# A three-layer interaction network on one core: the direct half of layer 1 read out of PSUM by VectorE at the start of its turn

## The chip, the core and the metric

The kernel runs on one core of a Trainium2 chip. The metric is the device time of one execution in microseconds (us), as the median of several runs. Engine names are those of the profile: PE is TensorE (PEld its weight loads), ACT is ScalarE, DVE is VectorE, POOL is GpSimd, SP is SyncE, which here only issues transfers.

## The reference

```python
for w, b in ((w0, b0), (w1, b1), (w2, b2)):          # prev = x at first
    wr = w.reshape(o, h, m)                          # o = 128, m = 40, h = 40, 64, 64
    out = jnp.einsum('bhd,bmd,ohm->bod', prev, x, wr) + b[None, :, None]
    out = jax.nn.relu(out)
    prev = out[:, :64]
    direct.append(out[:, 64:])
y = jnp.concatenate(direct, axis=1).sum(-1) @ wl.T   # b = 512, d = 16
```

Each layer multiplies every row of `prev` with every row of `x` elementwise, and contracts those products with a weight matrix. The first 64 outputs go on to the next layer; the other 64 (the direct half) are only summed over d and weighted at the end.

## The kernel before

The 512 x 16 = 8192 columns (b, d) are cut into 16 chunks of 512. For one chunk, layer 0 makes 7 tiles of products in `z0` (four pieces on DVE, `product0`), PE sums them with the weights into `acc0` (`sums0`), and ACT reads `acc0` out: `side_a0` and `side_b0` write relu of the first 64 rows twice over into two PSUM tiles `prev0_0` and `prev0_1` (the second in four instructions of 32 rows, L455), and `direct0` writes the other 64 rows to `direct01` in SBUF. Layer 1 takes `prev0` times the fields of x in 10 pieces of two tiles each (`product1`, L302, 128x1024). A piece is either whole (PE multiplies it in plain fp32, L605) or is split: ACT copies its high part (`high_part`, called `hi`, L437), POOL subtracts to get the low part (`low_part`, L420), and PE makes three products in fp32r for each tile (L607 to L609). All pieces of chunks 2 to 14 are split; of chunk 15 pieces 0, 1, 3, 5, 7 and 9 are whole. The sums land in `acc1`, which ACT reads out as it does `acc0`: `side_a1` (L448, L449), `side_b1` (four of L455) and `direct1` (L462). Layer 2 has 20 tiles in four pieces (`product2`, L302, 128x3072 twice and 128x2048 twice), PE sums them in `acc2` (`sums2`, L629), and only a direct half is read out (`evacuate2`, L507). DVE sums the direct halves over d (`sum01`, L340; `sum2`, L347).

The order of the work is written out by hand: `turn(c)` exists on DVE, ACT and PE, and runs for c = 0 to 16. Turn c works on three chunks at once: layer 2 of chunk c (and the last two pieces of chunk c-1, "late"), layer 1 of chunk c+1, layer 0 of chunk c+2. In short:

- DVE: the two late pieces of layer 2 (`p2_late(2)`, `p2_late(3)`), pieces 0 to 3 of layer 1 (`p1`), then `p2(0)`, `p1(4)`, `p1(5)`, `p2(1)`, layer 0's pieces and `p1(6)` to `p1(9)` with the sums over d between them.
- ACT: `hi(0)`, `side_a1(c)`, `hi(1)`, `direct1(c)`, `side_b1(c)` in two halves with `hi(2)` between them, `hi(3)`, `evacuate2(c-1)`, the copy of the next chunk of x to PSUM, `hi(4)` to `hi(9)`, and the read-out of `acc0` for chunk c+2.
- PE: the two late pieces of layer 2, `s1(0)`, `s1(1)`, `s2(0)`, `s1(2)`, `s1(3)`, layer 0 between `s1(3)` and `s1(6)`, `s1(6)` to `s1(9)`, `s2(1)`.

So the last piece of layer 1 of chunk c, `s1(9)`, is summed by PE near the end of its turn c-1; `s2(1)` follows it, and then PE's turn c begins. `s1(0)` of turn c overwrites `acc1`, and so waits until ACT has read out the chunk before (`prev1_made[1]`, counted by the last of the four L455).

Four waits matter around the read-out of `acc1`:

```python
act.wait_ge(z1_made, n + 1)                    # hi(s): its piece of product1
act.wait_ge(z1_used, SPLITS * (q + 1))         # side_a1(q): all ten pieces summed
act.wait_ge(z2_made, PIECES * (q - 1) + 3)     # side_a1(q): p2_late(2) has read prev1_0
act.wait_ge(z2_made, PIECES * q)               # side_b1(q, 0): p2_late(3) has read prev1_1
```

SP issues all loads in the order of its own loop; its waits are for DVE's products (a buffer of fields or of shifted rows is free when they are made). Each engine carries out its instructions in order.

Of the kernel before, what the change touches and what calls it, by code (L numbers as in the profile page):

```python
# [7 lines left out]
O = 128  # L8
H = O // 2
Q = H // 2  # L10
CHUNK = 512
CHUNKS = N // CHUNK
# [25 lines left out]
SPLITS = T1 // SPLIT  # L38
# [21 lines left out]
def cin_kernel(nc, xs, xf, w0a, w0b, w1, w2, bias, wl, out):  # L60
    fp32 = mybir.dt.float32
    fp32r = mybir.dt.float32r
    ALU = mybir.AluOpType
# [4 lines left out]
    with ctx:  # L68
# [14 lines left out]
        bias_sb = sb("bias_sb", [128, 3])  # L83
# [13 lines left out]
        direct01 = sb("direct01", [128, CHUNK])  # L97
# [10 lines left out]
        acc1 = pb("acc1", [128, CHUNK])  # L108
# [48 lines left out]
        def place(q, s):  # L157

            if q >= BY_PARTS:
                return s // SIDE, SPLIT * (s % SIDE)  # L160
            first = PARTS[1][0] // SPLIT
            if s < 2 * first:
                return s // first, SPLIT * (s % first)
            s, rest = s - 2 * first, SIDE - first
            return s // rest, SPLIT * (first + s % rest)
# [117 lines left out]
        @block.vector  # L283
        def _(dve):
            def product0(q, k):

                a, b = pair(k)
                if k == 0:
                    dve.wait_ge(own_in_psum, q + 1)
                dve.wait_ge(shifted_here[k], 16 * len(ROWS0) * (q + 1))  # L290
                if q >= 1:
                    dve.wait_ge(z0_used, PAIRS * (q - 1) + k + 1)
                nc.vector.tensor_tensor(  # L293
                    z0[0:P0, a * CHUNK:b * CHUNK].rearrange("p (t n) -> p t n", n=CHUNK),
                    own_ps[:, None, :].to_broadcast([P0, b - a, CHUNK]),
                    shifted[0:P0, a * CHUNK:b * CHUNK].rearrange("p (t n) -> p t n", n=CHUNK),
                    ALU.mult).then_inc(z0_made, 1)

            def product(z, prev, q, a, b):

                slot, at = fields(q, a)
                return nc.vector.tensor_tensor(  # L302
                    z.rearrange("p (t n) -> p t n", n=CHUNK),
                    prev[:, None, :].to_broadcast([128, b - a, CHUNK]),
                    slot[:, at * CHUNK:(at + b - a) * CHUNK].rearrange("p (t n) -> p t n", n=CHUNK), ALU.mult)

            def product1(q, s):

                n = SPLITS * q + s
                r, t = place(q, s)  # L310
                if t == 0:
                    dve.wait_ge(prev0_made[r], q + 1)
                if r == 0:
                    fields_ready(dve, q, int(t >= PARTS[1][0]))
                if n >= RING1:
                    if whole(n - RING1):
                        dve.wait_ge(z1_used, n - RING1 + 1)
                    else:
                        dve.wait_ge(z1_lo_made, parted(n - RING1))
                product(z1[:, n % RING1, :], prev0[r], q, t, t + SPLIT).then_inc(z1_made, 1)  # L320

            def product2(q, g):

                n = PIECES * q + g
                r, (a, b) = group(g)
                if g < 2:
                    dve.wait_ge(prev1_made[r], q + 1)
                if n == PIECES * LAST:
                    dve.wait_ge(z0_used, PAIRS * CHUNKS)
                elif n >= RING2:  # L330
                    dve.wait_ge(z2_used, n - RING2 + (n < PIECES * LAST))
                z, at = slot2(n)
                product(z[:, at:at + (b - a) * CHUNK], prev1[r], q, a, b).then_inc(z2_made, 1)

            def sum01(c):

                dve.wait_ge(direct0_out, min(c + 2, CHUNKS))
                if c >= 0:
                    dve.wait_ge(direct1_out, c + 1)
                nc.vector.tensor_reduce(feat01[:, (c + 1) * CB:(c + 2) * CB],  # L340
                                        direct01[:, :].rearrange("p (b d) -> p b d", d=D),
                                        AX, ALU.add).then_inc(feat01_done, 1)

            def sum2(q):

                dve.wait_ge(direct2_out, q + 1)
                nc.vector.tensor_reduce(feat2[:, q * (CB // 2):(q + 1) * (CB // 2)],  # L347
                                        direct2[:, :].rearrange("p (b d) -> p b d", d=D),
                                        AX, ALU.add).then_inc(feat2_done, 1)

            def turn(c):
                def p0(k):
                    if 0 <= c + 2 < CHUNKS:
                        product0(c + 2, k)

                def p1(s):
                    if 0 <= c + 1 < CHUNKS:
                        product1(c + 1, s)

                def p2(g):  # L360
                    if 0 <= c < CHUNKS:
                        product2(c, g)

                def p2_late(g):
                    if 0 <= c - 1 < CHUNKS:
                        product2(c - 1, g)

                p2_late(2)
                p2_late(3)
                p1(0)  # L370
                p1(1)
                p1(2)
                p1(3)
                p2(0)
                p1(4)
                p1(5)
                p2(1)
                p0(0)
                p0(1)
                p1(6)  # L380
                if c < CHUNKS:
                    sum01(c)
                if 0 <= c - 1 < CHUNKS:
                    sum2(c - 1)
                p1(7)
                p0(2)
                p1(8)
                p0(3)
                p1(9)

            nc.vector.memset(direct01[:, :], 0.0).then_inc(zeros_made, 1)
            for k in range(PAIRS):
                a, b = pair(k)
                dve.wait_ge(w0_here[k], 32)
                nc.vector.tensor_tensor(w0_sb[:, a * O:b * O], w0_sb[:, a * O:b * O], w0b_raw[:, a * O:b * O],
                                        ALU.add).then_inc(w0_summed, 1)
                product0(0, k)
            for s in range(3):
                product1(0, s)
            sum01(-1)  # L400
            for s in range(3, SPLITS):
                product1(0, s)
            for k in range(PAIRS):
                product0(1, k)
            for c in range(CHUNKS + 1):
                turn(c)
            dve.wait_ge(y_done, 1)
            nc.vector.tensor_copy(y_sb[:, 0:B - CB], y_most).then_inc(y_copied, 1)
            dve.wait_ge(y_done, 2)
            nc.vector.tensor_copy(y_sb[:, B - CB:B], y_last).then_inc(y_copied, 1)  # L410
# [20 lines left out]
        def _(act):  # L431
# [28 lines left out]
            def direct(layer, acc, direct_out):  # L460

                nc.scalar.activation(direct01[H * layer:H * (layer + 1), :], acc[H:O, :], RELU,  # L462
                                     bias=bias_sb[H:O, layer:layer + 1]).then_inc(direct_out, 1)
# [26 lines left out]
                    act.wait_ge(z2_made, PIECES * (q - 1) + 3)  # L490
                side_a(1, acc1, prev1, prev1_made)

            def direct1(q):
                act.wait_ge(feat01_done, q + 1)
                direct(1, acc1, direct1_out)

            def side_b1(q, quadrant):
                if quadrant == 0 and q >= 1:
                    act.wait_ge(z2_made, PIECES * q)
# [10 lines left out]
            def turn(c):  # L510
                def hi(s):
                    n = SPLITS * (c + 1) + s
                    if 0 <= c + 1 < CHUNKS and not whole(n):
                        high_part(n)

                hi(0)
                if 0 <= c < CHUNKS:
                    side_a1(c)
                hi(1)
                if 0 <= c < CHUNKS:  # L520
                    direct1(c)
                    side_b1(c, 0)
                    side_b1(c, 1)
                hi(2)
                if 0 <= c < CHUNKS:
                    side_b1(c, 2)
                    side_b1(c, 3)
                hi(3)
                if 0 <= c - 1 < CHUNKS:
                    evacuate2(c - 1)  # L530
                if 0 <= c + 2 < CHUNKS:
                    own_to_psum(c + 2)
                hi(4)
                hi(5)
                hi(6)
                hi(7)
                hi(8)
                hi(9)
                if 0 <= c + 2 < CHUNKS:
                    evacuate0(c + 2)  # L540
# [27 lines left out]
        def _(pe):  # L568
# [14 lines left out]
            def sums1(q, s):  # L583
# [2 lines left out]
                slot = n % RING1  # L586
                if s == 0 and q >= 1:
                    pe.wait_ge(prev1_made[1], q)
                r, t0 = place(q, s)
                if q == 0 and t0 in (a for a, _ in PARTS):  # L590
                    h = int(t0 > 0)
# [156 lines left out]
```

## Time and profile before

| | |
|---|---|
| median of 3 runs | 526.21 us (524.18 to 527.08) |
| the profiled execution | 524.82 us, of which the span of the core's instructions is 523.0 us |
| PE busy | 492.0 us, 94% of the span |
| DVE busy | 441.8 us, 84% |
| POOL busy | 336.3 us, 64% |
| ACT busy | 307.9 us, 59% |
| mean granted PE clock | 0.984 of full speed |
| DMA | 76.67 MB, mean 147 GB/s |

The profiled execution lies 1.4 us under the median and 1.8 us over its own span. The chain that ended last is 55% PE and 25% ACT. Clock figures are shares of the full 2.4 GHz: 1.00 is that level, 0.50 is the other, 1.2 GHz.

### The profile page before, as it was taken

Reading aid. Unit: us, or ns where it says so; the run is one execution under the profiler, and the core shown is the slowest. Engines: PE = TensorE matmul, PEld = TensorE weight load, DVE = VectorE, ACT = ScalarE, POOL = GpSimd, SP = SyncE. Lnnn points to the kernel's source line nnn. Section 1 sums busy time; section 2 is a strip of 40 time slices with the busy share of each in tenths; the row PEclk is TensorE's granted clock in tenths of the full one; section 3 lists DMA queues with packets and bytes.
Section 4 is the critical chain, followed back from the end, with each engine's and each line's share of the span. In section 5 each row is a group of like instructions: output and inputs, shape, how many; then the busy total and the mean of one; then the engine's idle time right before and its main releaser. Section 6 shows DMA issues by size and latency. Waiting matters only on the chain.

```text
span 523.0 us, 6693 instructions
## 1 busy us (share of the span) xinstructions
PE 492.0 (94%) x2454; PEld 308.2 (59%) x2454; DVE 441.8 (84%) x328; ACT 307.9 (59%) x398; POOL 336.3 (64%) x145
## 2 busy tenths in 40 slices
PE   6797399999999999999999999999999999999998
PEld 2343156666666666666666666666666666666564
DVE  2393599998989898998979899898979899897885
ACT  1322538567494857659394766849385675938230
POOL 0012058869869696978969686986968697793310
PEclk9799699999999999999999999999999999999999
DMA  8999747380837547191825629093653819130000
GB/s 203 242 252 233 220 136 218 111 241 15 235 102 199 154 134 219 46 251 57 248 105 162 190 84 269 2 244 109 191 162 124 228 35 253 65 122 0 1 1 0
DMA packets 24668, 76.67 MB, mean 147 GB/s; under 512 B 4347, under 2 KB 6332, under 8 KB 22588
## 3 DMA queue, kind: packets, MB, share of 16 engines
q1 hardware_dynamic: 23108, 75.38, 51.8%
q10 hardware_dynamic: 1528, 0.87, 0.8%
q8 instruction: 19, 0.31, 0.3%
q14 instruction: 13, 0.11, 0.1%
HBM read 76.23 MB, written 0.00 MB: 146 GB/s over the span
## 4 chain that ended last, share of the span: by engine, by line
PE 55%; ACT 25%; issue 9%; DMA 5%; SPq 3%; DVE 3%; POOL 0%; DVEq 0%; ACTq 0%
PE acc L578 16%; ACT prev L455 10%; PE acc L629 9%; PE acc L607 9%; PE acc L609 8%; PE acc L608 8%; ACT z_hi L437 8%; PE acc L605 5%; ACT prev L448 3%; DMA w_sb<-w 3%; DMA fields<-xf 2%; DVE z L302 2%; ACT direct L462 2%; ACT prev L449 2%; SPq L224 1%
## 5 line engine op out<-in xcount | busy, mean ns | idle before, releaser
L302 DVE TENSOR_TENSOR z<-prev,fields 128x1024 f32<-128x1024 f32 (+2 forms) x224 | 364.4, 1674 | 61.8 <-PE acc L629 32.1
L420 POOL TENSOR_TENSOR z_lo<-z,z_hi 128x1024 fp32r<-128x1024 f32 x140 | 330.4, 2393 | 126.3 <-ACT z_hi L437 126.3
L437 ACT CAST z_hi<-z 128x1024 fp32r<-128x1024 f32 x140 | 146.1, 1044 | 129.1 <-DVE z L302 106.9
L629 PE MATMUL acc<-z,w_sb 128*64 128x256 f32 x1280 | 145.1, 382 | 0.3 <-DVE z L302 0.3
L607 PE MATMUL acc<-z_hi,w_hi 128*128 128x512 f32 x280 | 130.4, 466 | 9.6 <-ACT prev L455 9.4
L629 PEld LDWEIGHTS acc<-z,w_sb 128*64 128x64 f32 x1280 | 89.1, 137 | 54.7 <-issue 12.0
L578 PE MATMUL acc<-z,w_sb 120*128 120x512 f32 x224 | 106.7, 607 | 4.5 <-DVE z L293 4.5
L609 PE MATMUL acc<-z_hi,w_lo 128*128 128x512 f32 x280 | 110.4, 394 | 0.0
L608 PE MATMUL acc<-z_lo,w_hi 128*128 128x512 f32 x280 | 110.2, 394 | 0.0
L455 ACT ACTIVATE prev<-acc,bias_sb 32x512 f32<-32x512 f32 x128 | 82.5, 644 | 2.2
L607 PEld LDWEIGHTS acc<-z_hi,w_hi 128*128 128x128 f32 x280 | 52.7, 188 | 41.6 <-issue 15.7
L293 DVE TENSOR_TENSOR z<-own_ps,shifted 120x1024 f32<-120x1024 f32 x64 | 68.0, 1082 | 3.2 <-DMA shifted<-xs 3.1
L578 PEld LDWEIGHTS acc<-z,w_sb 120*128 120x128 f32 x224 | 43.1, 194 | 44.9 <-issue 41.4
L608 PEld LDWEIGHTS acc<-z_lo,w_hi 128*128 128x128 f32 x280 | 52.9, 189 | 19.4 <-issue 10.3
L609 PEld LDWEIGHTS acc<-z_hi,w_lo 128*128 128x128 f32 x280 | 52.7, 188 | 11.7
L448 ACT ACTIVATE prev<-acc,bias_sb 64x512 f32<-64x512 f32 x32 | 20.7, 648 | 55.7 <-PE acc L578 48.5
L605 PE MATMUL acc<-z,w_raw 128*128 128x512 f32 x80 | 38.0, 623 | 12.9 <-DMA w_sb<-w 11.1
L605 PEld LDWEIGHTS acc<-z,w_raw 128*128 128x128 f32 x80 | 15.6, 200 | 32.1 <-issue 19.5
L424 POOL TENSOR_TENSOR w_lo<-w_raw,w_hi 128x2560 fp32r<-128x2560 f32 x1 | 5.6, 5624 | 36.4 <-ACT w_hi L562 36.4
L462 ACT ACTIVATE direct<-acc,bias_sb 64x512 f32<-64x512 f32 x32 | 21.9, 684 | 0.8
L449 ACT ACTIVATE prev<-acc,bias_sb 64x512 f32<-64x512 f32 x32 | 20.9, 652 | 0.4
L444 ACT COPY own_ps<-own 120x512 f32<-120x512 f32 x16 | 9.5, 591 | 8.9 <-DMA own<-xs 8.6
(33 smaller groups left out, 49.8 us busy)
## 6 DMA issues: line engine op xcount, KB each, us to landing
shifted<-xs SPq DMA_DIRECT2D x48, 384.0 KB
fields<-xf SPq DMA_DIRECT2D x32, 512.0 KB, 5.1
fields<-xf SPq DMA_DIRECT2D x16, 1024.0 KB, 6.2
fields<-xf SPq DMA_DIRECT2D x32, 256.0 KB, 6.6
shifted<-xs SPq DMA_DIRECT2D x48, 96.0 KB
own<-xs SPq DMA_DIRECT2D x16, 192.0 KB
shifted<-xs SPq DMA_DIRECT2D x16, 192.0 KB
own<-xs SPq DMA_DIRECT2D x16, 48.0 KB
```

Source lines behind the costliest of these rows:

```text
L293: nc.vector.tensor_tensor(z0[0:P0, a * CHUNK:b * CHUNK].rearrange("p (t n) -> p t n", n=CHUNK), own_ps[:, None, :].to_broadcast([P0, b - a ...
L302: return nc.vector.tensor_tensor(z.rearrange("p (t n) -> p t n", n=CHUNK), prev[:, None, :].to_broadcast([128, b - a, CHUNK]), slot[:, at ...
L420: nc.gpsimd.tensor_tensor(z1_lo[:, slot, :], z1[:, slot, :], z1_hi[:, slot, :].bitcast(fp32), ALU.subtract).then_inc(z1_lo_made, 1)
L437: nc.scalar.copy(z1_hi[:, n % RING1, :], z1[:, n % RING1, :]).then_inc(z1_hi_made, 1)
L448: nc.scalar.activation(prev[0][0:H, :], acc[0:H, :], RELU, bias=bias_sb[0:H, layer:layer + 1])
L455: last = nc.scalar.activation(prev[1][Q * quadrant:Q * (quadrant + 1), :], acc[src:src + Q, :], RELU, bias=bias_sb[src:src + Q, layer:laye ...
L578: last = nc.tensor.matmul(acc0[:, :], w0_sb[:, t * O:(t + 1) * O], z0[0:P0, t * CHUNK:(t + 1) * CHUNK], start=t == 0, stop=t == T0 - 1)
L605: last = nc.tensor.matmul(acc1[:, :], w1_raw[:, of], z1[:, slot, at], start=first, stop=end)
L607: nc.tensor.matmul(acc1[:, :], w1_hi[:, of], z1_hi[:, slot, at], start=first, stop=False)
L608: nc.tensor.matmul(acc1[:, :], w1_hi[:, of], z1_lo[:, slot, at], start=False, stop=False)
L609: last = nc.tensor.matmul(acc1[:, :], w1_lo[:, of], z1_hi[:, slot, at], start=False, stop=end)
L629: last = nc.tensor.matmul(acc[H * h:H * (h + 1), :], w2_sb[:, j * H:(j + 1) * H], z[:, at:at + HALF], start=g == 0 and t == a, stop=g == P ...
```

## The change

`direct1` moves from ACT to DVE. ACT's instruction (L462, called with `layer` 1) is gone from its place between `hi(1)` and `side_b1`. DVE gets a `tensor_scalar` that adds the bias and takes the maximum with zero, as the first instruction of each turn c from 0 to 15, ahead of the two late pieces. It waits until PE has summed all ten pieces of the chunk. PE's `s1(0)` now also waits for it, since it reads the `acc1` that `s1(0)` overwrites.

```diff
@@ DVE @@
+            def direct1(q):
+                dve.wait_ge(z1_used, SPLITS * (q + 1))
+                dve.wait_ge(small_here, 64)
+                nc.vector.tensor_scalar(direct01[H:O, :], acc1[H:O, :], bias_sb[H:O, 1:2], 0.0,
+                                        ALU.add, ALU.max).then_inc(direct1_out, 1)
+
             def sum01(c):
...
+                if c < CHUNKS:
+                    direct1(c)
                 p2_late(2)
                 p2_late(3)
                 p1(0)
@@ ACT @@
-            def direct1(q):
-                act.wait_ge(feat01_done, q + 1)
-                direct(1, acc1, direct1_out)
...
                 hi(1)
                 if 0 <= c < CHUNKS:
-                    direct1(c)
                     side_b1(c, 0)
                     side_b1(c, 1)
@@ PE @@
                 if s == 0 and q >= 1:
                     pe.wait_ge(prev1_made[1], q)
+                    pe.wait_ge(direct1_out, q)
```

On DVE, at the start of a turn (here turn 1; L338 is the new instruction, the two 128x2048 are the late pieces, the 128x1024 pieces 0 to 3 of layer 1, the 128x3072 is `p2(0)`). Before:

```order
L302 TENSOR_TENSOR z1<-prev0_1,fields1_1 128x1024 [waits z1_lo_made]
L302 TENSOR_TENSOR z2<-prev1_0,fields1_0 128x2048
L302 TENSOR_TENSOR z2<-prev1_1,fields1_0 128x2048 [waits z2_used]
L302 TENSOR_TENSOR z1<-prev0_0,fields0_0 128x1024 [waits z1_lo_made,fields0_0_here,prev0_0_made]
L302 TENSOR_TENSOR z1<-prev0_0,fields0_0 128x1024 [waits z1_lo_made,fields0_0_here] x2
L302 TENSOR_TENSOR z1<-prev0_0,fields1_2 128x1024 [waits z1_lo_made,fields1_2_here]
L302 TENSOR_TENSOR z2<-prev1_0,fields0_1 128x3072 [waits z2_used,prev1_0_made]
```

The same place now:

```order
L302 TENSOR_TENSOR z1<-prev0_1,fields1_1 128x1024 [waits z1_lo_made]
L338 TENSOR_SCALAR direct01<-acc1,bias_sb 64x512 [waits small_here,z1_used]
L302 TENSOR_TENSOR z2<-prev1_0,fields1_0 128x2048
L302 TENSOR_TENSOR z2<-prev1_1,fields1_0 128x2048 [waits z2_used]
L302 TENSOR_TENSOR z1<-prev0_0,fields0_0 128x1024 [waits z1_lo_made,fields0_0_here,prev0_0_made]
L302 TENSOR_TENSOR z1<-prev0_0,fields0_0 128x1024 [waits z1_lo_made,fields0_0_here] x2
L302 TENSOR_TENSOR z1<-prev0_0,fields1_2 128x1024 [waits z1_lo_made,fields1_2_here]
L302 TENSOR_TENSOR z2<-prev1_0,fields0_1 128x3072 [waits z2_used,prev1_0_made]
```

One instruction with a wait on `z1_used` now stands between the last piece of a turn and the two late pieces of the next; nothing else changes its place.

On ACT, at the same turn (L437 is `hi`, L448 and L449 `side_a1`, L455 `side_b1`, L462 `direct1`). Before:

```order
L437 CAST z1_hi<-z1 128x1024 [waits z1_used,z1_made]
L448 ACTIVATE prev1_0<-acc1,bias_sb 64x512 [waits z2_made,z1_used]
L449 ACTIVATE prev1_0<-acc1,bias_sb 64x512
L437 CAST z1_hi<-z1 128x1024 [waits z1_used,z1_made]
L462 ACTIVATE direct01<-acc1,bias_sb 64x512 [waits feat01_done]
L455 ACTIVATE prev1_1<-acc1,bias_sb 32x512 [waits z2_made]
```

Now (the change moves ACT's line numbers by 8):

```order
L445 CAST z1_hi<-z1 128x1024 [waits z1_used,z1_made]
L456 ACTIVATE prev1_0<-acc1,bias_sb 64x512 [waits z2_made,z1_used]
L457 ACTIVATE prev1_0<-acc1,bias_sb 64x512
L445 CAST z1_hi<-z1 128x1024 [waits z1_used,z1_made]
L463 ACTIVATE prev1_1<-acc1,bias_sb 32x512 [waits z2_made]
```

Only the `direct1` is gone; `hi(0)` stays ahead of `side_a1`.

## Rows read from the trace of the kernel before

**Rows 1.** The page: busy time by engine.
```profile
PE 492.0 (94%) x2454; PEld 308.2 (59%) x2454; DVE 441.8 (84%) x328; ACT 307.9 (59%) x398; POOL 336.3 (64%) x145
```

**Rows 2.** Waits: engine line waited for: total us, times, longest.
```profile
PE acc L607 <- ACT prev L455: 9.4, 13, 0.8
```

**Rows 3.** Timeline around turn 5's start, DVE and PE: start, us, instruction, idle before.
```profile
197.98 4.48 DVE L302 TENSOR_TENSOR z<-prev,fields 128x2048 f32<-128x2048 f32 x2
...
202.75 4.62 DVE L302 TENSOR_TENSOR z<-prev,fields 128x1024 f32<-128x1024 f32 x4 [0.29 <-ACT prev L449]
...
206.80 6.26 PE L629 MATMUL acc<-z,w_sb 128*64 128x256 f32 x56
...
209.73 8.88 DVE L302 TENSOR_TENSOR z<-prev,fields 128x3072 f32<-128x3072 f32 x4 [2.36 <-PE acc L629]
...
213.82 0.50 PE L607 MATMUL acc<-z_hi,w_hi 128*128 128x512 f32 x1 [0.76 <-ACT prev L455]
```

**Rows 4.** Timeline of ACT at the same place.
```profile
206.01 1.03 ACT L437 CAST z_hi<-z 128x1024 fp32r<-128x1024 f32 x1
...
207.07 0.65 ACT L448 ACTIVATE prev<-acc,bias_sb 64x512 f32<-64x512 f32 x1
...
208.32 1.03 ACT L437 CAST z_hi<-z 128x1024 fp32r<-128x1024 f32 x1
209.37 0.68 ACT L462 ACTIVATE direct<-acc,bias_sb 64x512 f32<-64x512 f32 x1
...
210.08 1.30 ACT L455 ACTIVATE prev<-acc,bias_sb 32x512 f32<-32x512 f32 x2
```

**Rows 5.** Windows, one turn: us, busy PE, PEld, DVE, ACT, POOL, clock, DMA, GB/s.
```profile
207.07:237.06 29.99, 29.23 (x156) 19.35 (x154) 27.33 (x21) 20.27 (x26) 23.59 (x10) 1.00 0.53 152
```

**Rows 6.** Lines by form: busy us, mean ns, idle before.
```profile
L293 DVE TENSOR_TENSOR z<-own_ps,shifted 120x512 f32<-120x512 f32 x16 | 10.9, 682 | 0.1
L462 ACT ACTIVATE direct<-acc,bias_sb 64x512 f32<-64x512 f32 x32 | 21.9, 684 | 0.8
L391 DVE MEMSET direct<- 128x512 f32 x1 | 0.5, 485 | 0.9 <-PEq L743 0.9
L420 POOL TENSOR_TENSOR z_lo<-z,z_hi 128x1024 fp32r<-128x1024 f32 x140 | 330.4, 2393 | 126.3 <-ACT z_hi L437 126.3
```

**Rows 7.** Timeline of PE where it stood for long, near the start.
```profile
14.12 7.55 PE L578 MATMUL acc<-z,w_sb 120*128 120x512 f32 x10 [3.27 <-DVE z L293]
...
26.02 17.40 PE L605 MATMUL acc<-z,w_raw 128*128 128x512 f32 x40 [1.78 <-DVE z L302]
...
60.57 5.67 PE L605 MATMUL acc<-z,w_raw 128*128 128x512 f32 x8 [11.13 <-DMA w_sb<-w]
```

**Rows 8.** Windows, PE alone: us, busy PE, granted clock, DMA, GB/s.
```profile
13.00:14.00 1.00, 0.00 (x0) 0.68 1.03 219
...
20.00:21.00 1.00, 1.00 (x3) 0.90 1.08 249
...
25.00:26.00 1.00, 0.00 (x0) 1.00 1.15 241
54.00:55.00 1.00, 0.00 (x0) 0.66 1.04 264
...
64.00:65.00 1.00, 1.00 (x3) 0.72 0.38 156
```

**Rows 9.** Timelines of ACT and PE at the start of turn 14.
```profile
476.96 0.65 ACT L448 ACTIVATE prev<-acc,bias_sb 64x512 f32<-64x512 f32 x1 [0.93 <-PE acc L609]
...
483.05 3.70 PE L605 MATMUL acc<-z,w_raw 128*128 128x512 f32 x8
```

**Rows 10.** Timelines of ACT, DVE and PE in the last turns.
```profile
502.66 0.65 ACT L448 ACTIVATE prev<-acc,bias_sb 64x512 f32<-64x512 f32 x1 [5.92 <-PE acc L605]
...
504.00 6.70 DVE L302 TENSOR_TENSOR z<-prev,fields 128x3072 f32<-128x3072 f32 x2 [2.47 <-ACT prev L449]
...
516.08 1.95 PE L629 MATMUL acc<-z,w_sb 128*64 128x256 f32 x16 [0.25 <-DVE z L302]
```

## The prediction
> **What bounds the kernel now.** The busy shares come first: PE is busy 94% of the span, DVE 84%, ACT 59% [rows 1]. The work is periodic, so I then read one turn: 29.99 us, in which PE is busy 29.23, DVE 27.33, ACT 20.27 and POOL 23.59, with the clock at 1.00 [rows 5]. PE bounds the turn; DVE has some 2.7 us to spare, DMA about half. PE's one repeated stop is `s1(0)` behind ACT's last L455: 13 times, 9.4 us in all [rows 2]. The timeline shows where it lies. Call t = 0 the moment at which PE has summed the last piece of layer 1 and ACT starts `side_a1` (207.07). PE goes on with layer 2 for 6.26 us (206.80 to 213.06), then stops for 0.76 us and starts `s1(0)` at 213.82, which is t = 6.75 [rows 3, 4].
>
> The row that decides this case is DVE's. It begins its two late pieces at 197.98, 9.1 us before t = 0, and pieces 0 to 3 of layer 1 at 202.75, 4.3 us before it; only then does it wait, at `p2(0)` [rows 3]. DVE runs ahead of PE by a third of a turn, and everybody else lives on that lead: `hi(0)` (206.01) is done on ACT before `side_a1` is due [rows 4].
>
> **What the change removes.** ACT loses 16 instructions of 0.68 us, 0.71 us from start to start (209.37 to 210.08) [rows 4]. That step is in the chain on which PE's 0.76 us stop hangs. Left alone it would give back 0.71 us in 13 turns, 9.2 us. PE's new wait costs nothing: `direct1` is done long before L455.
>
> **What it adds on DVE.** 16 `tensor_scalar` of 64x512 from PSUM to SBUF. No row shows one. The nearest is DVE's 120x512 product with one PSUM operand, 682 ns; a plain 128x512 fill takes 485, and ACT's own version 684 [rows 6]. I take 0.68 us, with 0.5 and 0.9 as ends. Four instructions of 1.22 us take 4.62 [rows 3], so each overlaps the next by 0.09 us, and 0.59 is added to DVE's turn. In a 29.99 us turn that would fit into the spare time.
>
> **What it moves: the wait.** The new instruction waits for t = 0 and is first in DVE's queue. Everything behind it loses its lead of 9.1 us. From t = 0, DVE now does: `direct1`, next start at 0.59; the two late pieces, 4.48 us less the overlap [rows 3], so `p1(0)` starts at 4.98 and ends at 6.20 (1.22 us each).
>
> ACT is then held behind it. `hi(0)` is ahead of `side_a1` in ACT's queue and needs `p1(0)`. It starts at about 6.23, and `side_a1` 1.06 us later (206.01 to 207.07 [rows 4]), at 7.3 in place of 0. (Its other wait, for `p2_late(2)`, ends at 2.9, and that of `side_b1` for `p2_late(3)` at 5.1; both are covered.) From `side_a1` to PE's `s1(0)` it took 6.75 us; without `direct1` it takes 6.04. `s1(0)` starts at 13.3. So **each full turn is longer by 13.3 - 6.75 = 6.6 us.** PE cannot use the time: behind `s2(1)` and the late pieces, which it ends by about 6.9 (`p2_late(3)` is ready at 5.1, its sums take some 1.8), the next thing in its queue is `s1(0)`.
>
> Does the rest of the turn follow PE? From `s1(0)` to the next t = 0 PE needs 237.06 - 213.82 = 23.24 us, so the turn is 36.6. DVE's work, 27.33 + 0.59 = 27.9 us, ends well before that; its last piece then needs one copy (1.03) and one subtraction (2.39), which gives 31.4, and `s1(9)` starts at about 35.0. POOL's ten subtractions from the end of `hi(0)`, 7.3 + 23.9, give 31.2 [rows 4, 6]. Both have over 3 us of room. The transfers that SP issues wait for DVE's products and shift with them, at half the queues' time; `direct1` issues none, and none is moved past it. I count them at nothing; a transfer for chunk c+2 has a turn to land.
>
> **Turns.** Turns 1 to 13 have this form: 13 x 6.6 = 85.8 us. In turn 0 DVE and PE both stand for other reasons: PE starts `s1(0)` only at 60.57, for a load [rows 7]; I count 0. In turn 14 pieces 0 and 1 are whole, so `side_a1` isn't behind a `hi`. But `hi(2)`, between the halves of `side_b1`, waits for `p1(2)`, which ends at 4.98 + 2 x 1.13 + 1.22 = 8.5; the copy and two L455 (1.07 + 1.30) give 10.9 for `s1(0)`, which stood at 483.05 - 476.96 = 6.1 [rows 9]: 4.8 us. In turn 15 `p2(0)` started 1.34 us after `side_a1`, and DVE's products set the end (PE waits 0.25 us for the last of them) [rows 10]. Now `direct1` and the late pieces come first, and it starts at 4.98: 3.6 us. Together 85.8 + 4.8 + 3.6 = **94.2 us**.
>
> **What the clock adds.** PE now stands from 6.9 to 13.3, 6.4 us, in every turn. The trace shows three stops near the start. After one of 3.27 us (to 14.12) and one of 11.13 us (to 60.57) the granted clock had fallen to 0.50; during one of 1.78 us (to 26.02) it stayed at 1.00 [rows 7, 8]. A stop of 6.4 us lies well inside. After the first, matmuls ran at 1.2 GHz from 14.12 to about 20.2 (the slice 20 to 21 has a mean of 0.90), 6.1 us; after the other from 60.57 to about 64.56 (mean 0.72 in 64 to 65), 4.0 us [rows 8]. At half the clock PE does half the work, so such a start costs 2.0 to 3.05 us; I take the middle, 2.5. PE bounds the turn from `s1(0)` on, so it all counts: 13 x 2.5 = 32.5 us. Turn 14's stop is 4.0 us, nearer to the shortest that brought a fall; I take the lower price, 2.0. Together **34.5 us**.
>
> The Trainium skill, "TensorE: Matmul & The Clock Gate", section "Why this matters for your kernels", speaks against this change: it asks that matmuls not be broken by idle gaps, since the clock drops to half. By that rule the sum is 653.5 us, without it 619.0. The trace agrees with it at two stops of three, the long ones.
>
> **Sum.** 524.8 + 94.2 + 34.5 = 653.5 us for a profiled execution. The median stood 1.4 us above it: **655 us**, +24%.
>
> Bounds. The stop: `direct1` between 0.5 and 0.9 us moves it by -0.2 to +0.2 us a turn, -2.6 to +2.9. Small gaps where DVE picks up again: 0 to 3 us. The clock: 2.0 to 3.05 us a turn, 28 to 42; since two starts are few, I allow 1.5 to 3.4, some 20 to 46. This gives about 637 to 672, and I take **634 to 672**.
>
> **Rivals.**
> - *The clock stays at 1.00.* The stop is as computed, but a single gap in a dense turn isn't enough: the two falls were near the start, and the one after 3.27 us followed sparse work. Against it stands that 6.4 us is twice that. 524.8 + 94.2 + 1.4 = 620 us. Chance 0.07.
> - *The clock stays low for longer.* Behind `s1(1)` comes layer 2 with its 128x256 matmuls; if they didn't bring it back and it took 10 us, each start would cost 5: 524.8 + 94.2 + 13 x 5 + 3 + 1.4 = 688 us. Both starts in the trace were over in 6.1 us. Chance 0.04.
> - *The low parts become the bound.* POOL has 3 to 4 us of room by the sum above. If its subtractions bunch (each also waits for a slot that PE frees late), 2 us more per turn give 655 + 26 = 681 us. It decides once the last low part comes after t = 35. Chance 0.04.
> - *Not slower.* DVE's wait would be free if DVE came to its turn no earlier than PE has summed `s1(9)`; then only ACT's 0.71 us is left, and 13 turns give 526.2 - 9.2 = 517 us. This decides at a lead of 0; with a lead under 4 us one could still come out even, as `p1(0)` and `hi(0)` would be little delayed. The row shows 9.1 us [rows 3]. Chance 0.02.
>
> **Chances.** Forecast 0.83, with its own spread inside 634 to 672; the cases at 620, 681 and 688 lie outside, and so does 517. Taking in one more case would only widen a range that already holds 8 in 10. A measurement of this kernel can tell about 0.5% from no change. Faster by over 0.5%: 0.01; within 0.5%: 0.01; slower: 0.98.
>
> **What the next profile would show.** Right: the late pieces on DVE start behind L338 and just after PE's last L609-type matmul; ACT's `hi(0)` waits for DVE some 6 us into the turn, `side_a1` begins at 7.3 and not at 0; PE has 13 stops of 6 to 6.5 us, released by ACT's last `side_b1`, 83 us or so in all; the turn is 38.5 to 39.7 us; the granted clock shows 0.50 for about 4 to 6 us after each stop; `direct1` on DVE takes about 0.68 us. Wrong: a turn of 36.6 us (clock), a PE stop released by POOL (low parts), late pieces that start before PE has summed `s1(9)` (the wait does not hold), or a stop much shorter than 6 us, which would mean that `hi(0)` does not hold `side_a1`.

## The result and the profile after

The changed kernel takes 648.16 us (median of 4 runs, 644.86 to 650.95), the kernel before in the same comparison 525.19 us. The ratio is 1.234, with a 95% interval of 1.226 to 1.241. The profiled execution took 644.86 us over a span of 643.1 us, 120.0 us more than the profiled one of before. It is the fastest of the four; the median stands 3.3 us above it.

The page's busy times, its clock line, and the waits of the kernel after (engine line waited for: us in total, times, longest):

```profile
PE 523.4 (81%) x2454; PEld 323.9 (50%) x2454; DVE 452.6 (70%) x344; ACT 297.5 (46%) x382; POOL 335.1 (52%) x145
...
PEclk9896997979989798997969989798897979989999
```

```profile
DVE direct L338 <- PE acc L613: 143.4, 14, 11.3
ACT z_hi L445 <- DVE z L302: 128.0, 30, 7.4
...
PE acc L611 <- ACT prev L463: 80.4, 13, 6.2
```

Beside [rows 1, 2]: VectorE's work grew by 10.8 us and ScalarE's fell by 10.4, as the move says. What changed the time is the last line. It is the same wait as before (`s1(0)` for ACT's last part of `side_b1`), 13 times as before, but 80.4 us in place of 9.4. VectorE stands 143.4 us in front of the new instruction. The lines to put beside [rows 3, 4], at the start of a turn, by engine:

```profile
241.75 0.76 DVE L338 TENSOR_SCALAR direct<-acc,bias_sb 64x512 f32<-64x512 f32 x1 [11.21 <-PE acc L613]
242.54 17.80 DVE L302 TENSOR_TENSOR z<-prev,fields 128x2048 f32<-128x2048 f32 x10
```

```profile
248.19 1.05 ACT L445 CAST z_hi<-z 128x1024 fp32r<-128x1024 f32 x1 [7.28 <-DVE z L302]
249.26 0.65 ACT L456 ACTIVATE prev<-acc,bias_sb 64x512 f32<-64x512 f32 x1
...
253.86 1.30 ACT L463 ACTIVATE prev<-acc,bias_sb 32x512 f32<-32x512 f32 x2
```

```profile
247.08 1.95 PE L633 MATMUL acc<-z,w_sb 128*64 128x256 f32 x16 [0.25 <-DVE z L302]
255.22 0.80 PE L611 MATMUL acc<-z_hi,w_hi 128*128 128x512 f32 x1 [6.19 <-ACT prev L463]
255.81 0.63 PE L612 MATMUL acc<-z_lo,w_hi 128*128 128x512 f32 x1
```

Read them from 241.75, t = 0 of the turn. VectorE runs ten products without a pause, so it isn't short of anything but its start. ScalarE's `hi(0)` waits for it until 6.4, and `side_a1` (L456) follows at 7.5, where it stood at 0. PE's `s1(0)` comes at 13.47 in place of 6.75. The matmul at 255.81 shows a second loss: it lasts 0.63 us, and in the kernel before such a one takes 0.39. The clock around this stop (windows, PE alone: us, busy, granted clock, DMA, GB/s):

```profile
252.00:253.00 1.00, 0.00 (x0) 0.82 0.06 16
253.00:254.00 1.00, 0.00 (x0) 0.50 0.00 0
...
258.00:259.00 1.00, 1.00 (x4) 0.50 0.00 0
259.00:260.00 1.00, 1.00 (x4) 0.77 0.00 0
260.00:261.00 1.00, 1.00 (x9) 1.00 0.00 0
```

It is at 1.2 GHz from within 252 to 253, in the stop, to about 259.5, that is for 4.3 us of work after the restart. Two whole turns (windows: us, busy PE, PEld, DVE, ACT, POOL, clock, DMA, GB/s), beside [rows 5]:

```profile
241.75:280.33 38.58, 31.71 (x156) 20.70 (x158) 28.00 (x21) 19.62 (x25) 23.49 (x10) 0.91 0.40 119
280.33:318.36 38.03, 31.16 (x156) 20.27 (x158) 28.00 (x21) 19.62 (x25) 23.53 (x10) 0.91 0.43 122
```

The turn grew from 29.99 to 38.58 and 38.03. `s1(0)` starts in turns 1 and 13 at 100.95 and 563.82; over those 12 turns the mean is 38.57 us, 8.6 us more than before. The stop explains 6.7 of them (13.47 - 6.75); the remaining 1.9 is PE's work at the lower clock.

### The profile page after: what moved, and what is told of

Its sections match the earlier page's. It is cut to its first block, busy times and chain, and to the rows that moved or that the text cites. A ratio compares the mean times of both kernels' runs of the same rounds, so it can differ in the third digit from the quotient of the medians.

```text
span 643.1 us, 6710 instructions
## 1 busy us (share of the span) xinstructions
PE 523.4 (81%) x2454; PEld 323.9 (50%) x2454; DVE 452.6 (70%) x344; ACT 297.5 (46%) x382; POOL 335.1 (52%) x145
## 4 chain that ended last, share of the span: by engine, by line
PE 65%; DVE 12%; ACT 9%; issue 8%; DMA 4%; SPq 3%; POOL 0%; DVEq 0%; ACTq 0%
PE acc L581 13%; PE acc L633 12%; PE acc L611 12%; PE acc L612 11%; PE acc L613 11%; DVE z L302 11%; ACT z_hi L445 4%; PE acc L609 4%; ACT prev L463 3%; DMA w_sb<-w 2%; DMA fields<-xf 2%; ACT prev L457 1%; SPq L200 1%; SPq L224 1%; POOL z_lo L428 0%
## 5 line engine op out<-in xcount | busy, mean ns | idle before, releaser
L611 PE MATMUL acc<-z_hi,w_hi 128*128 128x512 f32 x280 | 141.4, 505 | 80.6 <-ACT prev L463 80.4
L633 PE MATMUL acc<-z,w_sb 128*64 128x256 f32 x1280 | 153.3, 386 | 12.5 <-DVE z L302 12.5
L633 PEld LDWEIGHTS acc<-z,w_sb 128*64 128x64 f32 x1280 | 87.0, 138 | 78.1 <-DVE z L302 26.1
L612 PE MATMUL acc<-z_lo,w_hi 128*128 128x512 f32 x280 | 119.4, 426 | 0.0
L613 PE MATMUL acc<-z_hi,w_lo 128*128 128x512 f32 x280 | 119.0, 425 | 0.0
L338 DVE TENSOR_SCALAR direct<-acc,bias_sb 64x512 f32<-64x512 f32 x16 | 12.1, 756 | 149.5 <-PE acc L613 143.4
L611 PEld LDWEIGHTS acc<-z_hi,w_hi 128*128 128x128 f32 x280 | 58.8, 210 | 114.2 <-ACT prev L463 86.3
L612 PEld LDWEIGHTS acc<-z_lo,w_hi 128*128 128x128 f32 x280 | 59.4, 212 | 21.1 <-issue 10.3
L613 PEld LDWEIGHTS acc<-z_hi,w_lo 128*128 128x128 f32 x280 | 58.5, 209 | 13.8
L456 ACT ACTIVATE prev<-acc,bias_sb 64x512 f32<-64x512 f32 x32 | 20.7, 648 | 63.0 <-PE acc L581 49.5
L432 POOL TENSOR_TENSOR w_lo<-w_raw,w_hi 128x2560 fp32r<-128x2560 f32 x1 | 5.6, 5605 | 37.9 <-ACT w_hi L565 37.9
```

The source lines that it names most:

```text
L611: nc.tensor.matmul(acc1[:, :], w1_hi[:, of], z1_hi[:, slot, at], start=first, stop=False)
L612: nc.tensor.matmul(acc1[:, :], w1_hi[:, of], z1_lo[:, slot, at], start=False, stop=False)
L613: last = nc.tensor.matmul(acc1[:, :], w1_lo[:, of], z1_hi[:, slot, at], start=False, stop=end)
L633: last = nc.tensor.matmul(acc[H * h:H * (h + 1), :], w2_sb[:, j * H:(j + 1) * H], z[:, at:at + HALF], start=g == 0 and t == a, stop=g == P ...
```

## The experiments

### The wait alone

The kernel before, with `direct1` still on ACT, and only the wait added on VectorE:

```diff
@@ DVE turn @@
+                if c < CHUNKS:
+                    dve.wait_ge(z1_used, SPLITS * (c + 1))
                 p2_late(2)
```

> The kernel before, direct1 still on ACT, with nothing added but VectorE's wait for the last piece of layer 1 at the head of its turn. My theory: s1(0) starts about 13.45 us into the turn as in the changed kernel (0.79 us less on VectorE, 0.71 more on ACT); 13 stops of 6.1 to 6.3 us, 640 to 652 us. Rival (the instruction is the cost): within 1% of the kernel before.

Measured: 648.8 us, ratio 1.233 (1.228 to 1.237), the changed kernel's time within its spread. Its waits for VectorE and PE:

```profile
DVE z L302 <- PE acc L611: 155.1, 14, 12.1
PE acc L609 <- ACT prev L457: 90.8, 13, 7.0
```

PE stops 6.99 us in each of 13 turns, 0.8 us longer than in the changed kernel. The stop starts that much sooner, since VectorE has no `direct1` ahead of the late pieces; it ends at about the same place of the turn, since ACT's `direct1` is back in its chain. No instruction moved, and the whole loss is there. The instruction and the engine that carries it out are not the cause.

### The same instruction in VectorE's gap

```diff
@@ DVE turn @@
-                if c < CHUNKS:
-                    direct1(c)
                 p2_late(2)
...
                 p1(3)
+                if c < CHUNKS:
+                    direct1(c)
                 p2(0)
```

> The same instruction on VectorE, but behind piece 3 of layer 1 and ahead of p2(0), where VectorE waited 2.36 us in the kernel before. My theory (the place of the wait costs the time, not the work): the stop of PE at s1(0) shrinks from 0.76 to about 0.05 us in 13 turns, since ACT's chain is 0.71 us shorter and nothing on VectorE is late; 516 us, 1.5 to 2% faster than before. Rival (the work itself is the cost, VectorE at 84% busy cannot take 0.79 us more per turn, or its read of PSUM beside ACT's slows both): 530 us or more.

Measured: 515.7 us, ratio 0.980 (0.977 to 0.983): faster than the kernel before. VectorE around the place (timeline):

```profile
196.09 10.13 DVE L302 TENSOR_TENSOR z<-prev,fields 128x1024 f32<-128x1024 f32 x7
206.25 0.76 DVE L338 TENSOR_SCALAR direct<-acc,bias_sb 64x512 f32<-64x512 f32 x1
208.27 8.88 DVE L302 TENSOR_TENSOR z<-prev,fields 128x3072 f32<-128x3072 f32 x4 [1.26 <-PE acc L633]
```

and one turn of it (windows, columns as above):

```profile
205.51:234.79 29.28, 29.28 (x157) 19.37 (x157) 27.99 (x22) 19.52 (x26) 23.61 (x10) 1.00 0.53 154
```

VectorE comes to `direct1` 0.7 us after PE has summed the last piece (ACT's `side_a1` starts at 205.51), so the wait is already over, and the instruction lies in a pause that it shortens from 2.36 us [rows 3] to 1.26. PE is busy for the whole 29.28 us; its stop of 0.76 us is gone. VectorE has the same 28.0 us of work per turn as in the changed kernel, so that work was never the cost, and neither was VectorE's reading of `acc1` beside ScalarE's.

### Between the late pieces and layer 1

```diff
@@ DVE turn @@
-                if c < CHUNKS:
-                    direct1(c)
                 p2_late(2)
                 p2_late(3)
+                if c < CHUNKS:
+                    direct1(c)
                 p1(0)
```

> The changed kernel with direct1 on VectorE moved two places back, behind the two late pieces and ahead of p1(0). VectorE would come there 4.7 us before PE has summed the last piece. My theory (lost is what VectorE does less ahead of PE, carried on by hi(0)): p1(0) ends at 2.0 of the turn, side_a1 starts at 3.1, s1(0) at 9.15, 2.4 us later than before; turn 32.4 us, 556 us in all with the clock at 1.00; up to 581 us if a stop of 2.9 us still brings the clock down in each turn. Rival (any wait for PE ahead of layer 1 costs the same): 640 to 650 us.

Measured: 572.72 us, ratio 1.091 (1.089 to 1.093), between the 556 and the 581 us expected without and with the clock's fall in each turn. The stop of PE is 2.92 us in all 13 turns, as computed. Two turns of it, PE alone:

```profile
266.85:300.53 33.68, 30.76 (x154) 0.95 0.46 137
300.53:332.80 32.27, 29.35 (x154) 1.00 0.54 143
```

A turn with the clock at 1.00 takes 32.27 us (32.4 expected). Of the 12 turns between the first stop and the last, two were like it and ten took 33.6 to 33.8, 1.5 us more. So the time follows how much of VectorE's lead is taken: a wait where it stood 4.6 us ahead (the end of the late pieces, 202.46, to 207.07 [rows 3]) cost 2.3 us a turn at full clock, and one where it stood 9.1 us ahead cost 6.7.

### Another order on ACT

```diff
@@ ACT turn, on top of the changed kernel @@
-                hi(0)
                 if 0 <= c < CHUNKS:
                     side_a1(c)
-                hi(1)
-                if 0 <= c < CHUNKS:
                     side_b1(c, 0)
                     side_b1(c, 1)
-                hi(2)
+                hi(0)
                 if 0 <= c < CHUNKS:
                     side_b1(c, 2)
                     side_b1(c, 3)
+                hi(1)
+                hi(2)
                 hi(3)
```

> The changed kernel, but ACT reads out acc1 (side_a1 and half of side_b1) ahead of hi(0), the rest of side_b1 ahead of hi(1). My theory (ACT's read-out is held behind hi(0), which waits for VectorE): s1(0) starts at 9.9 us of the turn, when its low part is there, and stops about 1 us more for the next one; turn about 34.2 us at full clock, 585 us in all, or 610 us if the clock still falls in each turn. Rival (the order on ACT plays no part, VectorE's late products alone set the turn): 640 to 650 us as changed.

Measured: 598.65 us, ratio 1.140 (1.135 to 1.146), 50 us less than the changed kernel. PE no longer waits for ACT, but for POOL's low part of piece 0, which needs `hi(0)`:

```profile
PE acc L610 <- POOL z_lo L428: 45.3, 25, 2.9
```

```profile
201.48:235.91 34.43, 30.15 (x154) 18.99 (x155) 27.99 (x22) 19.41 (x26) 23.50 (x11) 1.00 0.45 134
444.00:481.02 37.02, 32.84 (x154) 20.58 (x155) 27.98 (x22) 19.50 (x26) 23.47 (x11) 0.91 0.41 125
```

Most turns take 34.4 us at full clock (34.2 expected), against 36.7 for the changed kernel without its clock loss. At four of the 13 stops the clock went to the lower level, and one such turn took 37.0. VectorE waits at the head of its turn here too. So the copies in front of ACT's read-out were worth 2.3 us of the 6.7; the other 4.4 remain because piece 0 itself comes late from VectorE, through ACT and POOL. Of the 50 us, 13 x 2.3 = 30 are this. The 12 turns took 34.8 us in the mean, only 0.3 to 0.4 above 34.4, where the changed kernel loses 1.9 to the clock; those 1.5 to 1.6 us in 13 turns are the other 20.

### Idle matmuls in the stop

To measure the clock by itself, PE gets matmuls of no use (weights by weights into `acc0`, free at that point) in turns 1 to 13:

```diff
@@ PE turn, on top of the changed kernel @@
                 s2_late(3)
+                if 1 <= c < LAST - 1:
+                    pe.wait_ge(prev0_made[1], c + 2)
+                    for _ in range(13):
+                        nc.tensor.matmul(acc0[:, :], w0_sb[:, 0:O], w0_sb[:, 0:CHUNK], start=True, stop=True)
                 s1(0)
```

> The changed kernel with 13 idle 128x512 matmuls (weights with weights, into acc0, which is free there) between the late pieces and s1(0) of turns 1 to 13, 5.6 us at full clock in a stop of 6.2 us. Its output is the same. My theory (1.9 us of each turn are lost to the lower clock after the stop): the granted clock stays at 1.00, the turn is 36.7 us, 618 to 624 us. Rival (the clock's fall costs nothing that isn't waited for anyway): 640 to 650 us.

Measured: 686.21 us, ratio 1.305 (1.300 to 1.309), far off both. The mistake was in my size for such a matmul, as the timeline shows:

```profile
261.33 11.43 PE L660 MATMUL acc<-w_sb 120*128 120x512 f32 x26
```

13 plain fp32 matmuls stand in the profile as 26 and take 11.4 us, not 5.6; they ran 5.2 us past the stop. The run decides nothing about the clock by itself. With 7:

> The changed kernel with 7 idle matmuls in the stop of turns 1 to 13, where 13 took 11.4 us and overfilled it: 7 take about 6.1 us of a stop of 6.2. My theory: clock 1.00 through the turn, turn 36.7 us, 618 to 624 us. Rival (the lower clock costs nothing): 640 to 650 us.

Measured: 622.06 us, ratio 1.186 (1.184 to 1.188). Two stretches of it, each as long as the expected turn, PE alone, and the idle matmuls of two turns in the timeline:

```profile
200.00:236.70 36.70, 36.02 (x172) 1.00 0.42 126
236.70:273.40 36.70, 36.02 (x172) 1.00 0.43 125
```

```profile
240.33 6.28 PE L660 MATMUL acc<-w_sb 120*128 120x512 f32 x14
276.97 6.28 PE L660 MATMUL acc<-w_sb 120*128 120x512 f32 x14
```

The matmuls do nothing, and the kernel is 26.1 us faster than the changed one, since PE starts `s1(0)` at the full clock. That is 2.0 us for each of 13 turns. Measured by the turn it is 1.9: the idle matmuls come every 36.64 us, as 29.99 + 6.7 says, and the changed kernel's mean turn is 38.57. With 4 of them:

> As before it, with 4 idle matmuls, 3.5 us at the start of the stop and 2.7 us of stop left. My theory: a stop of 2.7 us is about as long as those at which the clock mostly stayed, so 618 to 628 us. Rival (any long stop brings the clock down): 640 to 650 us.

Measured: 633.15 us in a single run, 5 us above the range and 7 under the rival's. PE stops 2.56 us per turn:

```profile
100.49:137.03 36.54, 33.30 (x162) 1.00 0.42 126
137.03:175.08 38.05, 34.81 (x162) 0.96 0.42 121
```

Of 12 turns five took 36.5 to 36.7 us and seven 37.9 to 38.2, with the clock partly down. So my sentence about "mostly stayed" was wrong for this length.

### Direct1 left out

`direct1` is taken from ACT and put nowhere, with the wait of `sum01` for it. The direct half of layer 1 is missing from the sum.

```diff
@@ ACT turn, on top of the kernel before @@
-                    direct1(c)
                     side_b1(c, 0)
@@ DVE sum01 @@
-                if c >= 0:
-                    dve.wait_ge(direct1_out, c + 1)
```

> The kernel before with direct1 taken away from ACT and put nowhere: the direct half of layer 1 is left out of the sum. My theory: this is all that the freed ACT time can give, 0.71 us in 13 turns, and equal to the kernel with direct1 in VectorE's gap: 514 to 518 us. Rival (the read-out in the gap still costs something): clearly below 514 us.

Measured: 515.73 us, ratio 0.982 (0.981 to 0.984). The kernel with the instruction in VectorE's gap took 515.7 (ratio 0.980), so there the read-out costs nothing that these runs can tell.

## Why the prediction held, and where its sizes were off

**The mechanism held.** VectorE's lead of 9.1 us was what the new wait took away; the wait alone reproduces the loss. ACT's `hi(0)` waited for `p1(0)`, and `side_a1` behind it. The wait was not replaced by a bound on VectorE or POOL: VectorE's turn is 28.0 us (27.9 forecast), and none of the 13 long stops of PE was released by POOL.

**The stop.** Forecast 13.3 us from t = 0 to `s1(0)`, measured 13.47, so 6.7 and not 6.6 us per turn. The difference is the price of the new instruction: 0.76 us where I took 0.68, and the next one starts 0.79 us after it, not 0.59. PE stood still for 6.19 us of it (6.4 forecast), since it ended the late pieces at t = 7.3 and not at 6.9.

**The last turns.** Turn 14: 11.1 us to `s1(0)` for 10.9. Turn 15, by the time from the read-out to the end of the span: 24.2 us against 20.3 before, 3.8 for 3.6. Together with the turns 96.2 us for 94.2.

**The clock was the mis-sized term.** Forecast 34.5 us (2.5 in each of 13 turns, 2.0 in turn 14). The profiled execution has 120.0 - 96.2 = 23.8 us left for it, and the medians of the kernels with and without the idle matmuls differ by 26.1. By the turn the loss was 1.9 us, not 2.5, and both factors of the 2.5 were too large. The two starts near the beginning of the trace had 4.0 and 6.1 us of work at 1.2 GHz, 5.05 in the mean; behind the restarts of the 12 full turns the clock stood there for 3.0 to 6.2 us, 4.4 in the mean. And the prediction counted half of that time as lost, where 1.9 of 4.4 is 0.44 of it: in the timeline the matmuls of a split piece start 0.43 us apart at the lower clock and 0.23 apart at full clock.

In turn 14, after a stop of 3.85 us, the clock stayed at 1.00 in this execution (windows, columns as above), so its 2.0 us are not in the 23.8:

```profile
595.00:611.00 16.00, 12.15 (x56) 6.60 (x53) 15.35 (x12) 4.82 (x6) 5.79 (x3) 1.00 0.01 1
```

That was luck of the execution that was profiled. Four other kernels have the same stop in turn 14, and in the profile of each the clock fell to 0.50, in the stop or up to 1.2 us behind it. The eight matmuls after it, first in the changed kernel, then with the wait alone and with 13, 7 and 4 idle matmuls:

```profile
599.33 3.70 PE L609 MATMUL acc<-z,w_raw 128*128 128x512 f32 x8 [3.85 <-ACT prev L463]
599.58 5.40 PE L607 MATMUL acc<-z,w_raw 128*128 128x512 f32 x8 [3.85 <-ACT prev L457]
638.61 5.40 PE L609 MATMUL acc<-z,w_raw 128*128 128x512 f32 x8 [3.85 <-ACT prev L463]
573.87 6.41 PE L609 MATMUL acc<-z,w_raw 128*128 128x512 f32 x8 [3.85 <-ACT prev L463]
584.67 6.65 PE L609 MATMUL acc<-z,w_raw 128*128 128x512 f32 x8 [3.85 <-ACT prev L463]
```

From there to the end of the span the changed kernel took 43.7 us, the three with idle matmuls 45.4, 46.4 and 46.7. So a price of 2.0 us for turn 14 was of the right size; whether an execution pays it was not certain.

**The total.** For a profiled execution the errors are +2.0 us in the turns and -10.7 in the clock: 644.8 for 653.5. The median stood 3.3 us above the profiled execution, not 1.4, so 648 us stand against 655.

The Trainium skill, "TensorE: Matmul & The Clock Gate", section "Why this matters for your kernels", asks that matmuls not be broken by idle gaps; the 26.1 us that useless matmuls gave back agree with it. The stop of 3.85 us behind which the clock was still at 1.00, one of five of that length, shows that a gap need not bring it down.

**The rivals.** "The clock stays" forecast 620 us and described what the 7 idle matmuls made, 622, but not the change. "Not slower" named 517 us for a lead that VectorE would not lose; the same instruction in the gap gives 515.7. The attribution to `hi(0)` was right for the changed kernel, but a part of it is shared: with `hi(0)` out of the way, POOL's low part holds `s1(0)` back and the turn is 34.4 us, so another order on ACT gave back only 2.3 us of a turn at full clock.

What stays open: what, beside the length of a stop, decides whether the clock falls. No run here was made to tell that.

## What to carry to other kernels

Before an instruction goes to another engine, ask where that engine is in time when the operand becomes ready, not how busy it is. An engine that runs ahead of the bound one lends its lead to all the others, and a wait at the head of its queue spends it at once; in its natural pause the same instruction is free and gives the full gain of the engine it left. And a stop of PE is worth more than its length: the matmuls behind it may run at half the clock.

## What the runs showed of the hardware

- Stops of about the same length had different ends. Between stops of 2.92 us, ten of 12 turns show the loss; with stops of 2.88 us (another order on ACT) the clock fell at four of 13; with 2.56 us seven of 12 turns lost about 1.5 us; and the stop of 3.85 us in turn 14 was followed by the lower clock in four kernels and by full clock in one. Near the start, a stop of 1.82 us (to 26.16, with 7 idle matmuls) was followed by a granted clock of 0.50 from 27 to 29 us, where one of 1.78 us in the kernel before left it at 1.00 [rows 7, 8].
- VectorE's `tensor_scalar` with a bias from SBUF, 64x512 fp32 from PSUM to SBUF, took 0.756 us in the mean of 16, while its 120x512 product with one PSUM operand took 0.682 [rows 6], and its successor started 0.03 us after its end, where products overlap by 0.09.
- A plain fp32 matmul of 120x512 stands in the profile as two, and takes 0.88 us at full clock when they follow each other (11.43 us for 13).
